# Experts' up projection: weights as the stationary operand, streamed per tile through two buffers

## The chip, the cores and the metric

The kernel runs on one core of one Trainium2 chip. The metric is the device time of one execution in microseconds (us). Before the change three runs gave 1207.01, 1208.43 and 1208.88 us; their median is 1208.43.

## The reference, cut to what matters

x is (8, 256, 256), that is 2048 tokens of width 256. Four residual steps follow one another, each gated by a tanh: attention with a 64-wide block mask and 16 heads; a mixture of 8 experts with two of them chosen per token; a second attention with 16 heads of 64; a second feed-forward block with a shared base and low-rank terms per expert. The change touches only the second step:

```
def moe_linear(xf, ids, W):            # W: [E, dout, din], ids: the expert of each row
    out = 0
    for e in range(8):
        out = out + where(ids == e, xf @ W[e].T, 0)
    return out
xn  = rms_norm(x, norm_scale)                      # x here: layer norm of the residual
w, idx = softmax(top_2(xn @ w_router.T))           # two experts a token: 4096 rows
up  = moe_linear(xf, ids, w_up)                    # w_up: (8, 1024, 256)
u, gate = split(up, 2)                             # 512 and 512 wide
h   = u * silu(gate)
down = moe_linear(h, ids, w_down)                  # w_down: (8, 256, 512)
out = sum over the two of down * w, plus x
```

## The kernel before

The program has three parts, one after another, with a barrier of all engines between them. Every matmul here is in 32-bit floats; a plain f32 matmul shows in the trace as two records, each with its own LDWEIGHTS (a load of the stationary operand), a transpose or an fp32r matmul as one.

**Part A** (phase_a, 0 to 322 us) does the first attention and the router for 8 batches, then writes each token's row, by an indirect DMA, into `rows_in`, a table in memory sorted by expert. SyncE's queue carries its loads in program order: x of batch 0, the context of batch 0, the attention weights, the rest of x, and then, after a wait, for each of the 8 experts the up weights (`w_up`, 1 MB, L319) and the down weights (`w_dn`, 0.5 MB, L320). Behind them stand the contexts of batches 1 to 7, `cT` (L325), each issued once TensorE is through with the one before. TensorE reads the context of batch 1 for the job `qk0` (L838), due near the end of batch 0.

**Part B** (experts_program, 322 to 561 us) works through 39 tiles of 128 rows. A tile belongs to one expert; its number is read from the table `exp_tab`. All buffers and PSUM banks of a tile are double, by the tile's parity u. For tile i:

- SyncE loads 128 rows into `xg` (L1035), after reading the first row's number from a table (`value_load`, L1034); it stores y of tile i (L1057) once ScalarE has copied it.
- TensorE transposes x (`turn_x`, L1120), ScalarE copies it scaled into `xgT` (L1074).
- TensorE computes `up` (L1128): x is the stationary operand (two 128x128 blocks, 256 deep), the weights of the tile's expert in `w_up` are the moving one, 512 columns at a time. Four matmuls, eight records; gate half first. The result has tokens on partitions.
- ScalarE takes silu of the gate half (L1080), VectorE multiplies it with the other half into `hh` (L1101).
- TensorE transposes `hh` with four transposes (L1155), VectorE copies the result into `hT` (L1108).
- TensorE computes `down` (L1140): `hT` blocks stationary, `w_dn` moving with 256 columns, four matmuls, eight records. ScalarE copies y (L1093).

TensorE's order in slot i is: transposes of hh(i), `up(i+1)`, `turn_x(i+2)`, `down(i)`. SyncE's in slot i is: `load(i+2)`, `store(i-1)`. ScalarE's: silu(i+1), xT copy (i+2), y copy (i). At the start of part B SyncE also issues the six loads for the next layer (L1046: wq and wk of 1 MB each and four small ones), right behind the first two loads of rows. All 8 experts' weights lie in on-chip memory from part A on, and TensorE begins part B with one wait for them.

**Part C** (phase_c, 561 us to the end) is the second attention and the last feed-forward block. Its first work is to split wq and wk, loaded in part B. It is not touched.

Of the kernel before, what the change touches and what calls it, by code (L numbers as in the profile page):

```python
# [31 lines left out]
F32 = mybir.dt.float32  # L32
# [6 lines left out]
P = 128  # L39
# [4 lines left out]
NH = 16  # L44
# [119 lines left out]
def build(nc, x, ctxT, g_x, g_f, Wq0, bq0, Wk0, bk0, Wv0, bv0, Wo0, bo0, nscale, w_routerT, w_upT, w_downT,  # L164
          Wq1, Wkv1, Wo1, bo1, wiT, bi, woT, bo3, loraAT, loraB, gate_wT, gate_b, out):
    with ExitStack() as whole:
        whole.enter_context(nc.allow_non_contiguous_dma(reason="small vectors onto partitions"))
        sem = lambda name: whole.enter_context(nc.semaphore(name))
        keep = lambda name, shape, dt=F32: whole.enter_context(nc.sbuf_tensor(name, shape, dt))
        heads_bank = whole.enter_context(nc.psum_tensor("heads_bank", [P, 4, 512], F32))  # L170
        bank = [heads_bank[:, i, :] for i in range(4)]
        bank += [whole.enter_context(nc.psum_tensor(f"bank{i}", [P, 512], F32)) for i in range(4, 8)]
        rows_in = nc.dram_tensor("rows_in", [ROWS_IN, D], F32, kind="Internal").ap()
        rows_out = nc.dram_tensor("rows_out", [ROWS_OUT, D], F32, kind="Internal").ap()

        x_all = keep("x_all", [P, NT, D])
        ident = keep("ident", [P, P])
        gates = keep("gates", [P, 4])
        ns = keep("ns", [P, DC])
        gap = keep("gap", [P, NT])  # L180
        mix = keep("mix", [P, 2, NT])
        pos_all = keep("pos_all", [P, 2, NT], U32)
        base = keep("base", [P, E])
        row_tab = keep("row_tab", [1, 40], I32)
        exp_tab = keep("exp_tab", [1, 40], I32)
        nhalf = keep("nhalf", [P, TT])


        w = dict(wq=keep("wq1", [P, DC, NH * HD1]), wk=keep("wk1", [P, DC, NH * HD1]), gb=keep("gb1", [P, E]),
                 crow1=keep("crow1", [P, D]), crow3=keep("crow3", [P, D]), bi=keep("bi1", [P, FC]))  # L190

        moe_loaded = sem("moe_loaded")
        pads_done = sem("pads_done")
        scattered = sem("scattered")
        tables_done = sem("tables_done")
        mixes_done = sem("mixes_done")

        w1_loaded = sem("w1_loaded")
        with ExitStack() as experts:
            w_up = experts.enter_context(nc.sbuf_tensor("w_up", [P, E * DC * 2 * HID], F32))  # L200
            w_dn = experts.enter_context(nc.sbuf_tensor("w_dn", [P, E * HC * D], F32))
            tab, tab2 = (experts.enter_context(nc.sbuf_tensor(n, [P, 40 * E], F32)) for n in ("tab", "tab2"))
            small = experts.enter_context(nc.sbuf_tensor("small", [P, 160], F32))
            w_up_v = w_up[:].rearrange("p (e c h) -> p e c h", e=E, c=DC)
            w_dn_v = w_dn[:].rearrange("p (e c h) -> p e c h", e=E, c=HC)
            phase_a(nc, locals())
            phase_b(nc, locals())
        phase_c(nc, locals())


def phase_a(nc, v):
# [7 lines left out]
    with ExitStack() as ctx:  # L219
# [84 lines left out]
        def _(sp):  # L304
# [11 lines left out]
            sp.wait_ge(wo_loaded, 16 * 2 * G0)  # L316
            sp.wait_ge(x_loaded, 16)
            for e in range(E):
                sp.dma_start(v["w_up_v"][:, e], v["w_upT"][e].rearrange("(c p) h -> p c h", p=P)).then_inc(moe_loaded, 16)  # L319
                sp.dma_start(v["w_dn_v"][:, e], v["w_downT"][e].rearrange("(c p) d -> p c d", p=P)).then_inc(moe_loaded, 16)  # L320

            def next_context(b):
# [671 lines left out]
def experts_program(nc, v, ctx):  # L994

    bank, ident, ns, row_tab, exp_tab = (v[k] for k in ("bank", "ident", "ns", "row_tab", "exp_tab"))
    w_up, w_dn, rows_in, rows_out = (v[k] for k in ("w_up", "w_dn", "rows_in", "rows_out"))
    sb = lambda name, shape, dt=F32: ctx.enter_context(nc.sbuf_tensor(name, shape, dt))
    sem = lambda name: ctx.enter_context(nc.semaphore(name))
    xg = sb("xg", [P, 2, D])  # L1000
    xgT = sb("xgT", [P, 2, DC * P])
    sg = sb("sg", [P, 2, HID])
    hh = sb("hh", [P, 2, HID])
    hT = sb("hT", [P, 2, HID])
    yy = sb("yy", [P, 2, D])
    loaded = [sem("rows0_loaded"), sem("rows1_loaded")]
    stored = [sem("rows0_stored"), sem("rows1_stored")]


    xT_ready, xT_taken, up_ready, silu_ready, h_ready = (sem(n) for n in (  # L1010
        "moe_xT_ready", "moe_xT_taken", "moe_up_ready", "moe_silu_ready", "moe_h_ready"))
    hT_ready, hT_taken, y_ready, y_taken = (sem(n) for n in ("moe_hT_ready", "moe_hT_taken", "moe_y_ready", "moe_y_taken"))
    X_BANK, U_BANK, GATE_BANK, HT_BANK, Y_BANK = bank[0], bank[1:3], bank[3:5], bank[5:7], bank[7]
    LOOPED = TILES - 3
    assert LOOPED % 2 == 0

# [14 lines left out]
    @block.sync  # L1031
    def _(sp):
        def load(i, u, t):
            row = sp.value_load(row_tab[0:1, bass.ds(i, 1)], min_val=0, max_val=PAD_ROW)  # L1034
            sp.dma_start(xg[:, u, :], rows_in[bass.ds(row, P), :]).then_inc(loaded[u], 16)  # L1035

        load(0, 0, 0)
        load(1, 1, 0)
        w = v["w"]
        for dst, src in ((w["wq"][:], v["Wq1"].rearrange("(c p) n -> p c n", p=P)),  # L1040
                         (w["wk"][:], v["Wkv1"].rearrange("(c p) n -> p c n", p=P)[:, :, 0:NH * HD1]),
                         (w["gb"][:], v["gate_b"].partition_broadcast(P)),
                         (w["crow1"][:], v["bo1"].partition_broadcast(P)),
                         (w["crow3"][:], v["bo3"].partition_broadcast(P)),
                         (w["bi"][:], v["bi"].rearrange("(c p) -> p c", p=P))):
            sp.dma_start(dst, src).then_inc(v["w1_loaded"], 16)  # L1046

        def slot(i, u, t):
            if exists(i + 2):
                sp.wait_ge(xT_ready, i + 1 + 2)  # L1050
                load(i + 2, u, t + 1)
            if later(i):
                store(i - 1, 1 - u)

        def store(i, u):
            sp.wait_ge(y_taken, i + 1 + 2)
            sp.dma_start(rows_out[bass.ds(i * P, P), :], yy[:, u, :]).then_inc(stored[u], 16)  # L1057

        tiles(sp, slot)
        store(TILES - 1, (TILES - 1) % 2)  # L1060
        for u in range(2):
            sp.wait_ge(stored[u], 16 * (1 + (TILES + 1 - u) // 2))

    @block.scalar
    def _(act):
        for k in (xT_ready, xT_taken, up_ready, silu_ready, h_ready, hT_ready, hT_taken, y_ready, y_taken):
            act.sem_inc(k, 2)
        for k in stored:
            act.sem_inc(k, 16)
# [27 lines left out]
    @block.vector  # L1097
    def _(dve):
        def gated(i, u):
            dve.wait_ge(silu_ready, i + 1 + 2)  # L1100
            dve.tensor_tensor(hh[:, u, :], U_BANK[u][:], sg[:, u, :], ALU.mult).then_inc(h_ready, 1)  # L1101

        gated(0, 0)

        def slot(i, u, t):
            dve.wait_ge(hT_ready, i + 1 + 2)
            dve.wait_ge(y_ready, i - 1 + 2)
            dve.tensor_copy(hT[:, u, :], HT_BANK[u][:]).then_inc(hT_taken, 1)  # L1108
            if exists(i + 1):
                gated(i + 1, 1 - u)  # L1110

        tiles(dve, slot)

    @block.tensor
    def _(pe):
# [4 lines left out]
                ins = pe.transpose(X_BANK[:, c * P:c * P + P], xg[:, u, c * P:c * P + P], ident[:])  # L1120
            ins.then_inc(xT_ready, 1)

        def up(i, u, e):
            pe.wait_ge(xT_taken, i + 1 + 2)
            pe.wait_ge(h_ready, i - 1 + 2)
            for half, o in ((1, GATE_BANK[u]), (0, U_BANK[u])):
                for c in range(DC):
                    ins = pe.matmul(o[:], xgT[:, u, c * P:c * P + P],  # L1128
                                    w_up[:, bass.ds(e * (DC * 2 * HID) + (c * 2 * HID + half * HID), HID)],
                                    start=c == 0, stop=c == DC - 1)  # L1130
            ins.then_inc(up_ready, 1)

        def expert(i):
            return pe.value_load(exp_tab[0:1, bass.ds(i, 1)], min_val=0, max_val=E - 1)

        def down(i, u, e):
            pe.wait_ge(hT_taken, i + 1 + 2)
            pe.wait_ge(y_taken, i + 2)
            for c in range(HC):
                ins = pe.matmul(Y_BANK[:, 0:D], hT[:, u, c * P:c * P + P],  # L1140
                                w_dn[:, bass.ds(e * (HC * D) + c * D, D)], start=c == 0, stop=c == HC - 1)
            ins.then_inc(y_ready, 1)

        pe.wait_ge(v["moe_loaded"], 16 * 2 * E)
        pe.wait_ge(y_taken, 2)
        turn_x(0, 0, 0)
        up(0, 0, expert(0))
        turn_x(1, 1, 0)

        def slot(i, u, t):  # L1150
            e, e1 = expert(i), expert(i + 1) if exists(i + 1) else None
            pe.wait_ge(h_ready, i + 1 + 2)
            pe.wait_ge(hT_taken, i - 1 + 2)
            for c in range(HC):
                ins = pe.transpose(HT_BANK[u][:, c * P:c * P + P], hh[:, u, c * P:c * P + P], ident[:])  # L1155
            ins.then_inc(hT_ready, 1)
            if exists(i + 1):
                up(i + 1, 1 - u, e1)
            if exists(i + 2):
                turn_x(i + 2, u, t + 1)  # L1160
            down(i, u, e)
# [765 lines left out]
```

## Time and profile before

| | us |
|---|---|
| median of three runs | 1208.43 |
| the profiled execution | 1205.96 |
| its span, first to last instruction | 1204.2 |
| TensorE busy in the span | 1048.7 (87%) |
| VectorE, ScalarE, GpSimd busy | 693.6, 500.3, 196.6 |
| mean granted TensorE clock | 0.95 of full |

The page of the profile gives shares of the whole span, so it is to be read together with a table by stretch, as the three parts have different limits. The times of single instructions come from the timeline. A matmul's duration there includes its way through the array, so that consecutive matmuls overlap: what one costs is read from the distance between starts. The same holds for weight loads. Consecutive instructions of one kind are merged in a timeline row, with their count, the start of the first and the time from there to the end of the last.

### The profile page before, as it was taken

What the parts mean: (1) busy time and instruction counts of PE and PEld (TensorE: products, weight loads), DVE (VectorE), ACT (ScalarE), POOL (GpSimd) and SP (SyncE); (2) the same over time, 40 slices, a digit from 0 to 9 for tenths busy, and PEclk for the clock granted to TensorE, in tenths of its full rate; (3) what the DMA queues carried; (4) which work ended last, traced back from release to release, by engine and by line L of the source; (5) the groups of instructions that cost most, each with busy time, mean ns of one, the idle gap of its engine ahead of it and who ended that gap; (6) DMA issues with size and microseconds to landing.
All of it is one profiled execution on the core that took longest, in us unless ns stands there. A gap on an engine that the chain in (4) does not pass through costs nothing. (4 is left out here: it accounts for less than half of the span.)

```text
span 1204.2 us, 23723 instructions
## 1 busy us (share of the span) xinstructions
PE 1048.7 (87%) x7658; PEld 794.2 (66%) x7659; DVE 693.6 (58%) x1596; ACT 500.3 (42%) x1665; POOL 196.6 (16%) x252
## 2 busy tenths in 40 slices
PE   2588888886299999995689999999999999999987
PEld 2466666664156666663577788787887878878765
DVE  3456676764322222223577677776867778676653
ACT  1577667762022222223354453444434344353312
POOL 4304443434200000003240101101001110000000
PEclk9899899987599999998799999999999999999998
DMA  8800000000311111112400000101001010000000
GB/s 260 291 10 28 26 19 21 26 15 35 132 50 46 44 44 48 44 48 78 154 25 4 27 1 1 36 0 35 0 0 35 0 35 0 8 2 1 10 9 10
DMA packets 38866, 49.84 MB, mean 41 GB/s; under 512 B 6528, under 2 KB 33536, under 8 KB 38816
## 3 DMA queue, kind: packets, MB, share of 16 engines
q1 hardware_dynamic: 34352, 40.28, 10.1%
q0 software_dynamic: 3120, 8.52, 2.2%
q10 hardware_dynamic: 1344, 0.40, 0.2%
q8 instruction: 29, 0.48, 0.2%
q14 instruction: 21, 0.17, 0.0%
HBM read 36.60 MB, written 12.58 MB: 41 GB/s over the span
## 5 line engine op out<-in xcount | busy, mean ns | idle before, releaser
L1448 ACT ACTIVATE prob<-heads_bank,nmax 128x256 f32<-128x256 f32 x256 | 119.8, 476 | 142.2 <-DVE nmax L1692 142.2
L1128 PE MATMUL heads_bank<-w_up,xgT 128*128 x236 | 110.6, 606 | 0.8 <-ACT xgT L1074 0.8
L1101 DVE TENSOR_TENSOR hh<-heads_bank,sg 128x512 f32<-128x512 f32 x39 | 27.0, 692 | 141.0 <-ACT sg L1080 141.0
L512 ACT ACTIVATE prob<-heads_bank,nmax 128x128 f32<-128x128 f32 (+1 forms) x256 | 104.2, 433 | 9.4 <-DVE nmax L719 9.4
L1698 DVE COPY wv<-heads_bank 128x512 f32<-128x512 f32 x128 | 87.6, 685 | 10.3 <-PE heads_bank L1837 9.4
L1692 DVE TENSOR_REDUCE nmax<-heads_bank 128x2 f32<-128x512 f32 x128 | 82.0, 682 | 17.8 <-PE heads_bank L1848 16.5
L1837 PE MATMUL heads_bank<-ident,prob 128*128 128x128 f32 x512 | 84.5, 288 | 2.3 <-DVE wv L1698 2.3
L1837 PEld LDWEIGHTS heads_bank<-ident,prob 128*128 128x128 f32 x512 | 54.0, 141 | 36.5 <-issue 20.4
L1128 PEld LDWEIGHTS heads_bank<-w_up,xgT 128*128 128x128 f32 x236 | 44.4, 195 | 49.7 <-issue 49.7
L1140 PE MATMUL bank<-w_dn,hT 128*128 x312 | 73.9, 380 | 0.9 <-DVE hT L1108 0.9
L1861 PE MATMUL heads_bank<-wv,V 128*64 128x256 f32 x512 | 70.3, 396 | 0.0
L1423 ACT ACTIVATE pre<-pre 128x256 f32<-128x256 f32 x64 | 26.7, 418 | 95.8 <-DVEq L1648 95.8
L1311 POOL TENSOR_SCALAR lnw<-mv 128x2 f32<-128x2 f32 x16 | 3.6, 223 | 377.0 <-DVE mv L1490 220.3
L1603 DVE TENSOR_TENSOR qk_lo<-bank,qk_hi 128x512 fp32r<-128x512 f32 x64 | 44.2, 691 | 30.5 <-ACT qk_hi L1406 29.4
L1140 PEld LDWEIGHTS bank<-w_dn,hT 128*128 128x128 f32 x312 | 56.3, 190 | 7.6 <-issue 1.6
L1819 PE MATMUL bank<-wd,hT 128*128 128x256 f32 x256 | 59.0, 385 | 2.4 <-DVE hT L1582 2.4
L1794 PE MATMUL bank<-wo,wk 128*128 128x256 f32 x256 | 58.0, 379 | 0.6 <-DVE xp L1622 0.6
L512 ACT ACTIVATION_READ_ACCUMULATOR prob<-heads_bank,nmax 128x1 f32 x256 | 55.9, 218 | 0.0
L1819 PEld LDWEIGHTS bank<-wd,hT 128*128 128x128 f32 x256 | 48.4, 193 | 9.0 <-issue 2.8
L718 DVE TENSOR_REDUCE nmax<-heads_bank 128x2 f32<-128x256 f32 x64 | 26.9, 420 | 46.5 <-PE heads_bank L924 45.9
L1794 PEld LDWEIGHTS bank<-wo,wk 128*128 128x128 f32 x256 | 47.5, 190 | 6.9 <-DVE xp L1622 1.0
L1448 ACT ACTIVATION_READ_ACCUMULATOR prob<-heads_bank,nmax 128x1 f32 x256 | 52.0, 203 | 0.0
(300 smaller groups left out, 2716.5 us busy)
## 6 DMA issues: line engine op xcount, KB each, us to landing
w_up<-w_upT SPq DMA_DIRECT2D x8, 1024.0 KB, 14.1
xg<-rows_in SPq DMA_DIRECT2D x39, 128.0 KB, 2.0
rows_out<-yy SPq DMA_DIRECT2D x39, 128.0 KB, 1.7
w_dn<-w_downT SPq DMA_DIRECT2D x8, 512.0 KB, 12.2
cT<-ctxT SPq DMA_DIRECT2D x8, 256.0 KB, 2.8
cT_raw<-ctxT SPq DMA_DIRECT2D x8, 256.0 KB, 2.7
out<-ob SPq DMA_DIRECT2D x8, 256.0 KB, 2.1
x_all<-x SPq DMA_DIRECT2D x1, 1792.0 KB, 12.7
```

The source lines that it names most:

```text
L512: return act.activation(prob[:, s % NPT, c0:c1], S_BANK[s % G0][:, c0:c1], ACT.Exp, bias=nmax[:, s // G0 % 2, t, s % G0:s % G0 + 1], accum ...
L1101: dve.tensor_tensor(hh[:, u, :], U_BANK[u][:], sg[:, u, :], ALU.mult).then_inc(h_ready, 1)
L1128: ins = pe.matmul(o[:], xgT[:, u, c * P:c * P + P], w_up[:, bass.ds(e * (DC * 2 * HID) + (c * 2 * HID + half * HID), HID)], start=c == 0, ...
L1140: ins = pe.matmul(Y_BANK[:, 0:D], hT[:, u, c * P:c * P + P], w_dn[:, bass.ds(e * (HC * D) + c * D, D)], start=c == 0, stop=c == HC - 1)
L1448: ins = act.activation(prob[:, s % 4, t * S:t * S + S], S_BANK[s % 2][:, t * S:t * S + S], ACT.Exp, bias=nmax[:, s % 4, t:t + 1], accum_ou ...
L1603: dve.tensor_tensor(qk[1][:, p % 2, :], r[:], qk[0][:, p % 2, :].bitcast(F32), ALU.subtract).then_inc(taken, 1)
L1692: dve.tensor_reduce(nmax[:, (s + h) % 4, :], S_BANK[h][:].rearrange("p (t k) -> p t k", t=TT), AX.X, ALU.max, negate=True).then_inc(nmax_r ...
L1698: dve.tensor_copy(pT[:, (s - 2) % NPT1, :], T_BANK[:]).then_inc(pT_taken, 1)
L1794: ins = mm(r[:, 0:D], oTn[:, g, t * P:t * P + P], wo[:, g, :], start=g == 0, stop=g == NP1 - 1)
L1819: ins = mm(r[:, 0:D], hT[:, c, t * P:t * P + P], wd[:, c, :], start=c == 0, stop=c == FC - 1)
L1837: ins = pe.transpose(o[:, kt * S + t * P:kt * S + t * P + P], p[:, t * S + kt * P:t * S + kt * P + P], ident[:])
L1861: ins = mm(O_BANK[HD1 * j:HD1 * j + HD1, 0:S], V[:, g // 2 % 2, kt, g % 2 * P + HD1 * j:g % 2 * P + HD1 * j + HD1], pT[:, (2 * g + j) % NP ...
```

## The change

Three things change together. The roles in `up` are exchanged: the weights of the tile's expert become the stationary operand, one 128x128 block per matmul, and x (128 columns) the moving one, so that the result comes out already transposed, with hidden units on partitions. It takes 16 matmuls for the former four. The transposes of `hh`, the copy behind them and their two PSUM banks are gone; VectorE's product is written to `hT` at once. And the up weights are no longer resident: part A does not load them, and in part B SyncE loads the 1 MB of a tile's expert into one of two buffers, two tiles ahead, when `up` of the tile that used this buffer is done. The two first are loaded as part B begins; the six loads of the next layer are moved from there to SyncE's slot 37 of 0 to 38 (LOOPED is 36).

```diff
@@ phase_a, SyncE
             for e in range(E):
-                sp.dma_start(v["w_up_v"][:, e], v["w_upT"][e].rearrange("(c p) h -> p c h", p=P)).then_inc(moe_loaded, 16)
                 sp.dma_start(v["w_dn_v"][:, e], v["w_downT"][e].rearrange("(c p) d -> p c d", p=P)).then_inc(moe_loaded, 16)
@@ experts_program
+    w_up = sb("w_up", [P, 2, DC, 2 * HID])
-    hh = sb("hh", [P, 2, HID])
+    w_loaded, w_free = [sem("w_up0_loaded"), sem("w_up1_loaded")], sem("w_up_free")
-    X_BANK, U_BANK, GATE_BANK, HT_BANK, Y_BANK = bank[0], bank[1:3], bank[3:5], bank[5:7], bank[7]
+    X_BANK, U_BANK, GATE_BANK, Y_BANK = bank[0], bank[1:3], bank[3:5], bank[7]
@@ SyncE
+        def weights(i, u):
+            e = sp.value_load(exp_tab[0:1, bass.ds(i, 1)], min_val=0, max_val=E - 1)
+            sp.dma_start(w_up[:, u], v["w_upT"][bass.ds(e, 1)].rearrange("e (c p) h -> p (e c) h", p=P)).then_inc(w_loaded[u], 16)
+
         load(0, 0, 0)
+        weights(0, 0)
         load(1, 1, 0)
-        w = v["w"]
-        for dst, src in ((w["wq"][:], v["Wq1"].rearrange("(c p) n -> p c n", p=P)),
...
-            sp.dma_start(dst, src).then_inc(v["w1_loaded"], 16)
+        weights(1, 1)
+
+        def next_layer():
+            w = v["w"]
+            for dst, src in ((w["wq"][:], v["Wq1"].rearrange("(c p) n -> p c n", p=P)),
...
+                sp.dma_start(dst, src).then_inc(v["w1_loaded"], 16)
 
         def slot(i, u, t):
             if exists(i + 2):
                 load(i + 2, u, t + 1)
             if later(i):
                 store(i - 1, 1 - u)
+            if exists(i + 2):
+                sp.wait_ge(up_ready, i + 1 + 2)
+                sp.sem_inc(w_free, 1)
+                weights(i + 2, u)
+            if isinstance(i, int) and i == LOOPED + 1:
+                next_layer()
@@ VectorE
         def gated(i, u):
             dve.wait_ge(silu_ready, i + 1 + 2)
-            dve.tensor_tensor(hh[:, u, :], U_BANK[u][:], sg[:, u, :], ALU.mult).then_inc(h_ready, 1)
+            dve.wait_ge(y_ready, i - 1 + 2)
+            dve.tensor_tensor(hT[:, u, :], U_BANK[u][:], sg[:, u, :], ALU.mult).then_inc(h_ready, 1)
         def slot(i, u, t):
-            dve.wait_ge(hT_ready, i + 1 + 2)
-            dve.wait_ge(y_ready, i - 1 + 2)
-            dve.tensor_copy(hT[:, u, :], HT_BANK[u][:]).then_inc(hT_taken, 1)
             if exists(i + 1):
                 gated(i + 1, 1 - u)
@@ TensorE
-        def up(i, u, e):
+        def up(i, u, t):
             pe.wait_ge(xT_taken, i + 1 + 2)
+            pe.wait_ge(w_loaded[u], t * 16 + 16)
             pe.wait_ge(h_ready, i - 1 + 2)
             for half, o in ((1, GATE_BANK[u]), (0, U_BANK[u])):
-                for c in range(DC):
-                    ins = pe.matmul(o[:], xgT[:, u, c * P:c * P + P],
-                                    w_up[:, bass.ds(e * (DC * 2 * HID) + (c * 2 * HID + half * HID), HID)],
-                                    start=c == 0, stop=c == DC - 1)
+                for n in range(HC):
+                    for c in range(DC):
+                        k = half * HID + n * P
+                        ins = pe.matmul(o[:, n * P:n * P + P], w_up[:, u, c, k:k + P],
+                                        xgT[:, u, c * P:c * P + P], start=c == 0, stop=c == DC - 1)
             ins.then_inc(up_ready, 1)
         def down(i, u, e):
-            pe.wait_ge(hT_taken, i + 1 + 2)
+            pe.wait_ge(h_ready, i + 1 + 2)
-        pe.wait_ge(v["moe_loaded"], 16 * 2 * E)
+        pe.wait_ge(v["moe_loaded"], 16 * E)
         def slot(i, u, t):
-            e, e1 = expert(i), expert(i + 1) if exists(i + 1) else None
-            pe.wait_ge(h_ready, i + 1 + 2)
-            pe.wait_ge(hT_taken, i - 1 + 2)
-            for c in range(HC):
-                ins = pe.transpose(HT_BANK[u][:, c * P:c * P + P], hh[:, u, c * P:c * P + P], ident[:])
-            ins.then_inc(hT_ready, 1)
+            e = expert(i)
             if exists(i + 1):
-                up(i + 1, 1 - u, e1)
+                up(i + 1, 1 - u, t + u)
```

## Rows read from the trace of the kernel before

**Rows 1.** The page, busy time by engine: us, share of the span, instructions.

```profile
PE 1048.7 (87%) x7658; PEld 794.2 (66%) x7659; DVE 693.6 (58%) x1596; ACT 500.3 (42%) x1665; POOL 196.6 (16%) x252
```

**Rows 2.** Busy time of each engine by stretch; the first row names the columns.

```profile
core 0: us, PE busy (x) PEld busy (x) DVE busy (x) ACT busy (x) POOL busy (x), PEclk, DMA share, GB/s
...
50.00:60.00 10.00, 4.41 (x14) 3.38 (x14) 0.80 (x4) 1.23 (x3) 5.02 (x7) 0.66 0.32 109
60.00:322.00 262.00, 199.89 (x2230) 147.63 (x2230) 166.34 (x499) 158.19 (x614) 96.24 (x111) 0.89 0.08 27
...
332.00:546.00 214.00, 212.81 (x805) 131.33 (x804) 51.19 (x74) 54.63 (x147) 0.00 (x0) 1.00 0.14 45
```

**Rows 3.** Timeline of one expert tile: start us, us, engine, line, operation, count.

```profile
448.69 1.89 PE L1140 MATMUL bank<-w_dn,hT 128*128 x8
...
450.42 0.60 PE L1155 MATMUL bank<-ident,hh 128*128 128x128 f32 x4
450.69 0.37 ACT L1093 COPY yy<-bank 128x256 f32<-128x256 f32 x1 [0.83 <-PE bank L1140]
450.86 1.88 PE L1128 MATMUL bank<-w_up,xgT 128*128 x4
...
451.26 0.36 SPq L1057 DMA_DIRECT2D rows_out<-yy  x1
...
454.29 0.38 PE L1120 MATMUL heads_bank<-ident,xg 128*128 128x128 f32 x2
```

**Rows 4.** Part A, matmuls of 8 columns (L878): their weight loads, durations and one group.

```profile
L878 PEld LDWEIGHTS bank<-wr,x2T x64: 186/192/338, 103.1 to 304.6; 128*128 128x128 f32 x64
...
103.06 0.97 PEld L878 LDWEIGHTS bank<-wr,x2T 128*128 128x128 f32 x8 [0.44 <-DVE oTn L632]
```

**Rows 5.** Timeline of part C: first and last of nine fp32r matmuls of 256 columns.

```profile
701.70 0.27 PE L1752 MATMUL bank<-x3T_hi,wi_hi 128*128 128x256 f32 x1
...
702.65 0.28 PE L1752 MATMUL bank<-x3T_lo,wi_hi 128*128 128x256 f32 x1
```

**Rows 6.** SyncE's loads of rows: all (ns, min/median/max), and the first two on the timeline.

```profile
L1035 SPq DMA_DIRECT2D xg<-rows_in x39: 332/336/362, 322.3 to 539.8; - x39
...
322.33 1.47 SPq L1035 DMA_DIRECT2D xg<-rows_in  x2
```

**Rows 7.** The page's DMA issues (KB each, us to landing), and GB/s in fortieths of 321 to 345 us.

```profile
xg<-rows_in SPq DMA_DIRECT2D x39, 128.0 KB, 2.0
...
wq<-Wq SPq DMA_DIRECT2D x1, 1024.0 KB, 5.5
...
hT<-wiT SPq DMA_DIRECT2D x1, 1024.0 KB, 4.8
...
GB/s 0 0 0 22 195 10 292 55 389 382 423 416 382 423 430 423 141 131 209 157 120 0 55 164 0 0 0 0 27 0 0 0 0 14 219 0 135 84 0 0
```

**Rows 8.** Timeline of the first expert tile's up projection.

```profile
326.08 6.47 PE L1128 MATMUL heads_bank<-w_up,xgT 128*128 x8 [0.82 <-ACT xgT L1074]
```

**Rows 9.** Timeline of the last tile: up projection, VectorE's product, down projection.

```profile
549.79 3.60 PE L1128 MATMUL heads_bank<-w_up,xgT 128*128 x8
...
554.06 0.69 DVE L1101 TENSOR_TENSOR hh<-heads_bank,sg 128x512 f32<-128x512 f32 x1 [3.38 <-ACT sg L1080]
...
556.43 1.99 PE L1140 MATMUL bank<-w_dn,hT 128*128 x8 [0.87 <-DVE hT L1108]
```

**Rows 10.** Part A from 41 to 59 us: timeline, and the landing of the context loads (us).

```profile
41.46 4.63 SPq L325 DMA_DIRECT2D cT<-ctxT  x1
...
44.53 0.63 ACT L481 COPY xnT<-bank 128x512 f32<-128x512 f32 x1
...
46.97 0.27 PE L910 MATMUL bank<-ident,prob 128*128 128x128 f32 x1
...
54.99 2.04 PE L838 MATMUL bank<-xnT,wq 128*128 128x256 f32 x4 [7.75 <-DMA cT<-ctxT]
...
DMA to landing us min/median/max: 2.6/2.8/13.4
```

More of the change, by code:

```diff
@@ L199, in build @@
         with ExitStack() as experts:
-            w_up = experts.enter_context(nc.sbuf_tensor("w_up", [P, E * DC * 2 * HID], F32))
             w_dn = experts.enter_context(nc.sbuf_tensor("w_dn", [P, E * HC * D], F32))
@@ L203, in build @@
             small = experts.enter_context(nc.sbuf_tensor("small", [P, 160], F32))
-            w_up_v = w_up[:].rearrange("p (e c h) -> p e c h", e=E, c=DC)
             w_dn_v = w_dn[:].rearrange("p (e c h) -> p e c h", e=E, c=HC)
@@ L996, in experts_program @@
     bank, ident, ns, row_tab, exp_tab = (v[k] for k in ("bank", "ident", "ns", "row_tab", "exp_tab"))
-    w_up, w_dn, rows_in, rows_out = (v[k] for k in ("w_up", "w_dn", "rows_in", "rows_out"))
+    w_dn, rows_in, rows_out = (v[k] for k in ("w_dn", "rows_in", "rows_out"))
     sb = lambda name, shape, dt=F32: ctx.enter_context(nc.sbuf_tensor(name, shape, dt))
     sem = lambda name: ctx.enter_context(nc.semaphore(name))
+    w_up = sb("w_up", [P, 2, DC, 2 * HID])
     xg = sb("xg", [P, 2, D])
@@ L1007, in experts_program @@
     stored = [sem("rows0_stored"), sem("rows1_stored")]
+    w_loaded, w_free = [sem("w_up0_loaded"), sem("w_up1_loaded")], sem("w_up_free")
     xT_ready, xT_taken, up_ready, silu_ready, h_ready = (sem(n) for n in (
         "moe_xT_ready", "moe_xT_taken", "moe_up_ready", "moe_silu_ready", "moe_h_ready"))
-    hT_ready, hT_taken, y_ready, y_taken = (sem(n) for n in ("moe_hT_ready", "moe_hT_taken", "moe_y_ready", "moe_y_taken"))
-    X_BANK, U_BANK, GATE_BANK, HT_BANK, Y_BANK = bank[0], bank[1:3], bank[3:5], bank[5:7], bank[7]
+    y_ready, y_taken = sem("moe_y_ready"), sem("moe_y_taken")
+    X_BANK, U_BANK, GATE_BANK, Y_BANK = bank[0], bank[1:3], bank[3:5], bank[7]
     LOOPED = TILES - 3
@@ L1035, in load @@
             sp.dma_start(xg[:, u, :], rows_in[bass.ds(row, P), :]).then_inc(loaded[u], 16)
+        def weights(i, u):
+            e = sp.value_load(exp_tab[0:1, bass.ds(i, 1)], min_val=0, max_val=E - 1)
+            sp.dma_start(w_up[:, u], v["w_upT"][bass.ds(e, 1)].rearrange("e (c p) h -> p (e c) h", p=P)).then_inc(w_loaded[u], 16)
         load(0, 0, 0)
+        weights(0, 0)
         load(1, 1, 0)
-        w = v["w"]
-        for dst, src in ((w["wq"][:], v["Wq1"].rearrange("(c p) n -> p c n", p=P)),
[L1041 to L1045, printed above, removed]
-            sp.dma_start(dst, src).then_inc(v["w1_loaded"], 16)
+        weights(1, 1)
+        def next_layer():
+            w = v["w"]
+            for dst, src in ((w["wq"][:], v["Wq1"].rearrange("(c p) n -> p c n", p=P)),
+                             (w["wk"][:], v["Wkv1"].rearrange("(c p) n -> p c n", p=P)[:, :, 0:NH * HD1]),
+                             (w["gb"][:], v["gate_b"].partition_broadcast(P)),
+                             (w["crow1"][:], v["bo1"].partition_broadcast(P)),
+                             (w["crow3"][:], v["bo3"].partition_broadcast(P)),
+                             (w["bi"][:], v["bi"].rearrange("(c p) -> p c", p=P))):
+                sp.dma_start(dst, src).then_inc(v["w1_loaded"], 16)
         def slot(i, u, t):
@@ L1065, in _ @@
     def _(act):
-        for k in (xT_ready, xT_taken, up_ready, silu_ready, h_ready, hT_ready, hT_taken, y_ready, y_taken):
+        for k in (xT_ready, xT_taken, up_ready, silu_ready, h_ready, y_ready, y_taken):
             act.sem_inc(k, 2)
@@ L1142, in down @@
             ins.then_inc(y_ready, 1)
-        pe.wait_ge(v["moe_loaded"], 16 * 2 * E)
+        pe.wait_ge(v["moe_loaded"], 16 * E)
         pe.wait_ge(y_taken, 2)
         turn_x(0, 0, 0)
-        up(0, 0, expert(0))
+        up(0, 0, 0)
         turn_x(1, 1, 0)
         def slot(i, u, t):
-            e, e1 = expert(i), expert(i + 1) if exists(i + 1) else None
-            pe.wait_ge(h_ready, i + 1 + 2)
-            pe.wait_ge(hT_taken, i - 1 + 2)
-            for c in range(HC):
-                ins = pe.transpose(HT_BANK[u][:, c * P:c * P + P], hh[:, u, c * P:c * P + P], ident[:])
-            ins.then_inc(hT_ready, 1)
+            e = expert(i)
             if exists(i + 1):
-                up(i + 1, 1 - u, e1)
+                up(i + 1, 1 - u, t + u)
             if exists(i + 2):
```

## The prediction

> **What bounds the kernel now.** I read the busy shares first: TensorE has work in 87% of the span [rows 1]. Since that is a mean over three parts, the stretches come next [rows 2]: in the middle one (332 to 546 us, the experts) TensorE is busy 212.81 of 214.00 us at the full clock (1.0, 2.4 GHz), so there a tile costs what its matmuls cost. In the first part one stretch stands out, 50 to 60 us, busy 4.41 of 10 us at clock 0.66.
>
> One tile in the order of time [rows 3]: eight matmul records of `up` (two per 32-bit matmul), two transposes of x, eight records of `down`, four transposes of `hh`. The starts give the pitches: `up` (454.29 - 450.86) / 8 = 0.429 us a record for 512 columns, the `hh` transposes (450.86 - 450.42) / 4 = 0.109, the x transposes the same, `down` (450.42 - 448.69) / 8 = 0.216 for 256 columns. Sum: 3.43 + 0.22 + 1.73 + 0.44 = 5.82 us a tile.
>
> **The change on TensorE.** `up` becomes 16 matmuls of 128 columns, 32 records, and every record has a 128x128 load of its own. The moving side needs 0.109 each (the transposes have the same 128 columns of 32 bits). The load side shows where eight matmuls of only 8 columns each have a full 128x128 f32 load: the eight loads take 0.97, the last one 0.19 of it, so seven steps of (0.97 - 0.19) / 7 = 0.111 [rows 4]. A load's own duration of 0.19 is thus not its pitch. And since 256-column records run at 0.216, and not at 0.216 + 0.111, loads lie beside streams. Where a stream of about 0.107 and a load meet in each record, the fp32r projections give (702.65 - 701.70) / 8 = 0.119 [rows 5]. Lower end 0.109, upper end 0.119; I take 0.112, as the operands here are the plain f32 ones. `up` is then 32 x 0.112 = 3.58 (+0.15), the `hh` transposes go (-0.44), and what TensorE must do in a tile falls to 3.58 + 0.22 + 1.73 = 5.53 us. Alone this would be worth 0.29 us a tile, 11 us in all. The removed `hT` copy of VectorE lay beside TensorE's work and brings nothing.
>
> The Trainium skill (TensorE: Matmul & The Clock Gate, Back-to-back issue gap) says that a sustained stream of load and matmul pairs of 128 columns runs at about 81 ns where the streaming alone would be 56. By that ratio, as an estimate, a record here would take 0.109 x 81 / 56 = 0.158 and the forecast would rise by some 26 us; [rows 5], with 0.119 at a like stream, speak against it.
>
> **The added wait.** The weights of tile i+2 go into the buffer that `up(i)` has read, and SyncE issues them behind `store(i-1)`, which waits for ScalarE's copy of y(i-1). `down(i-1)` comes after `up(i)` and the x transposes in TensorE's order. With U the start of the last `up(i)` record: x transposes and `down` until its last record, 0.11 + 0.22 + 7 x 0.216 = 1.84; from there (448.69 + 1.51 = 450.20) to the copy at 450.69, 0.49; copy 0.37; from its end at 451.06 to the store's issue at 451.26, 0.20; the issue 0.36 [rows 3]. That is U + 3.26. Then a wait, a semaphore step, and reading the expert number: two loads in a row on SyncE take 1.47, of which 2 x 0.34 is issuing, so 0.79 lies between [rows 6]; with the two extra steps 0.95. The weights are issued at U + 4.2.
>
> How long 1 MB takes is in the landings: 4.8 and 5.5 us for two loads of that size, the second with rows in front of it [rows 7]. I take 4.9, since here only a small store is in front. Lower end: the transfer alone at 423 GB/s is 2.5, and a 128 KB load lands after 2.0, of which 0.3 is transfer, so 4.2. Upper end 5.5. TensorE resumes 0.05 later, and its first load has no matmul to hide under, 0.10. So `up(i+2)` starts at U + 4.2 + 4.9 + 0.15 = U + 9.25. Without the wait it would start at U + 2.06 (x transposes, `down`) + 3.47 (the other `up`) + 2.06 = U + 7.59. The wait therefore ends last, and two tiles take 9.25 + 31 x 0.112 = 12.72 us, 6.36 a tile instead of 5.82. TensorE idles 0.83 us a tile; queued behind its wait are the x transposes, `down` and the next tile, and behind them ScalarE and VectorE, which have slack. SyncE's own next load and store are behind the weights' issue and fit: 0.36 + 1.4 + 1.3 us of 6.36.
>
> **The same step at the start.** The first weights are now loaded when the experts begin. Load 0 is issued at 322.33, the weights one step later, where load 1 stood, at 323.46 [rows 6]; landing and start at 323.46 + 4.9 + 0.15 = 328.5. Before, `up(0)` started at 326.08 [rows 8]: 2.4 us later. The clock was low in that first group, 6.47 us for eight records against 8 x 0.429 + 0.16 = 3.6 at full clock; I carry the loss over, 2.9. U0 = 328.5 + 3.47 + 2.9 = 334.9. `up(1)` follows ScalarE's silu and xT copy, about 1.85 later, at 336.7, with its last record at 340.2; `up(2)` starts at 342.3 without a wait, last record 345.8. From there two chains: `up(3)` at 340.2 + 9.25 = 349.5, `up(4)` at 345.8 + 9.25 = 355.0, and 17 steps of 12.72 later `up(38)` at 571.3, its last record at 574.7. `down(38)` waits for VectorE's product, which ends 1.95 after U (554.06 + 0.69 = 554.75, with the last `up` record at 549.79 + 7 x 0.429 = 552.8 [rows 9]); last record at 574.7 + 2.15 + 1.51 = 578.4. Before it was 556.43 + 1.51 = 557.9 [rows 9]. **The experts part: +20.5 us.** The loads for the next layer (2 MB, 5.0 us at 423 GB/s), moved to SyncE's slot 37, sit in front of the last two stores; they have some 9 us. I charge 0.5, with 0 and 3 as ends.
>
> **What the removed loads give back.** In the first part 8 MB of `w_up` leave SyncE's queue. The load of the context for batch 1 stands behind them: it is issued at 41.46, its issue takes 4.63, and it lands 13.4 after; TensorE stands from 46.97 to 54.99, a 7.75 us wait ended by exactly this transfer, and then runs the eight matmuls of `qk0` at half clock, the first four in 2.04 instead of about 4 x 0.216 + 0.16 = 1.0 [rows 10]. With only 4 MB ahead (10 us at 423 GB/s from 18 us on) the context lands long before 47. What is late next is ScalarE's copy of xT, done at 44.53 + 0.63 = 45.2, before TensorE gets there. Gain 7.75, and up to 2 x 1.0 more if the clock stays up; ends 6 (VectorE's statistics for later batches, which now fill the hole, come into the path) and 9.5. I take 9.0.
>
> **Sum.** -9.0 + 20.5 + 0.5 = +12.0. The profiled execution took 1205.96 us (span 1204.2), so 1218 on its scale. The median of the runs is 1208.43, 2.5 higher, so the forecast is **1220 us**.
>
> **Rivals.**
> - *The weights land sooner.* At the lower end, 4.2 us, the period is 6.01 and the experts part costs 0.35 x 38 = 13 us less: **1207**. For it: nothing else is on the queue. Against: no 1 MB row is under 4.8. The Trainium skill (DMA: Bandwidth & Descriptors, Anatomy of one DMA) has 2.0 us plus bytes over 436 GB/s for the software path, 4.4 us for this size; as an estimate that gives 1211. Chance 0.08.
> - *The wait never ends last* (the faster side): this needs the landing 9.25 - 7.59 = 1.66 us sooner, 3.2 us after the issue, or an issue as much earlier. Then the period is 5.53: 37 x 0.29 = 10.7 less than before, start +2.4 and -0.6, end -1.4, the first part -9, next layer +0.5: **1189**. For it: the transfer alone is 2.5 us. Against: the 128 KB load already needs 2.0. The mechanism decides from a landing at 4.3 on, where the sum is nil: 12.0 / 19 = 0.6 us sooner than forecast. Chance 0.04.
> - *The clock falls in the new holes.* The first part, where TensorE is busy 199.89 of 262 us, has a mean clock of 0.89 [rows 2]. If the experts, then busy 5.53 / 6.36 = 87% of the time, lose half as much, their mean clock is 0.95 and 0.05 x 240 = 12 us of work come late, of which the wait hides a part: **1230**. Against: the holes are under 2 us. Chance 0.11.
> - *Loads pace `up`.* If half of each load stays uncovered, a record costs 0.109 + 0.055 = 0.164, `up` 5.1 and a period (9.25 + 5.1) / 2 = 7.18: **1250**. If loads of 0.19 ran one after another, TensorE alone needs 8.03 a tile: about 1282. Against both: [rows 4, 5]. Chance 0.07 together.
> - The forecast itself: 0.70.
>
> **Range and chances.** Unknown sizes around the forecast: landing -13 to +11, issue point +-0.3 us (+-5), record 0.109 to 0.119 (-2 to +4), phase A +3 to -0.5, the end +2.5. The range 1204 to 1238 leaves out the no-wait case, the load-paced cases and a corner of the others. A difference under 0.2% (2.4 us) is what a measurement of this kernel can't tell from none. Faster by more: 0.04 and half of the soon-landing cases and tails, 0.10. Within: 0.09. Slower: 0.81.
>
> **What would show it.** After: L1128's records 0.112 apart; in steady tiles a hole of 1.2 to 2 us in every second tile or about 0.8 in each, ended by the transfer into `w_up`, with 12.7 us between landings into one buffer; weights issued 4.2 us after the last `up` record and landing 4.9 later; no hole at 47 us; the experts part ending near 570 on the new scale (578 less 9, against 561). It is wrong if the holes are absent, if the records are more than 0.12 apart, or if the 47 us hole stays.

## The result and the profile after

The changed kernel takes 1221.89 us (median of four runs, 1218.69 to 1223.19), beside 1207.72 for the kernel before, measured with it: ratio 1.0123, interval 1.0098 to 1.0147. The forecast was 1220 and slower. The profiled execution took 1218.69 us (span 1216.8, before 1204.2), 12.7 more than the profiled one of before.

The account goes by part. I take the first load of SyncE's queue in each part as its start. In the kernel before, part B starts at 322.33 [rows 6]; part C starts with this row of its timeline (start us, duration us, engine, line, operation):

```profile
560.96 0.40 SPq L1263 DMA_DIRECT2D cT_raw<-ctxT  x1
```

And these are the starts of part B and part C on the timeline of the changed kernel:

```profile
314.06 0.36 SPq L1033 DMA_DIRECT2D xg<-rows_in  x1
...
573.89 0.39 SPq L1270 DMA_DIRECT2D cT_raw<-ctxT  x1
```

| | before | after | difference | predicted |
|---|---|---|---|---|
| part A | 322.33 | 314.06 | -8.3 | -9.0 |
| part B, experts | 238.63 | 259.83 | +21.2 | +20.5 and +0.5 |
| part C | 643.24 | 642.9 | -0.3 | 0 |
| span | 1204.2 | 1216.8 | +12.6 | +12.0 |

The page of the changed kernel, busy time and two of its DMA issues (KB each, us to landing):

```profile
PE 1040.6 (86%) x8438; PEld 857.4 (70%) x8439; DVE 666.7 (55%) x1557; ACT 500.3 (41%) x1665; POOL 196.4 (16%) x252
...
w_up<-w_upT SPq DMA_DIRECT2D x39, 1024.0 KB, 4.9
xg<-rows_in SPq DMA_DIRECT2D x39, 128.0 KB, 3.9
```

TensorE's busy time fell by 8 us against [rows 1], though the kernel is slower: a smaller busy sum says nothing where the engine now waits. How long it is idle, the table by stretch shows, with the columns of [rows 2]: stretch, length, busy time of PE, PEld (TensorE's weight loads), DVE (VectorE), ACT (ScalarE) and POOL (GpSimd), clock, DMA share, GB/s.

```profile
50.00:60.00 10.00, 6.69 (x69) 4.47 (x67) 5.16 (x15) 6.71 (x26) 5.17 (x7) 0.83 0.00 1
...
322.00:560.00 238.00, 213.18 (x1574) 196.08 (x1574) 25.59 (x37) 54.66 (x147) 0.00 (x0) 1.00 0.59 201
```

In part B TensorE is idle 24.8 of 238 us, where before it was idle 1.2 of 214 [rows 2], and its clock stays at full. Two tiles in the order of time, from the timeline of the changed kernel, show what the holes wait for:

```profile
549.40 0.37 ACT L1105 COPY yy<-bank 128x256 f32<-128x256 f32 x1 [0.92 <-PE bank L1152]
549.79 3.83 PE L1141 MATMUL heads_bank<-xgT,w_up 128*128 128x128 f32 x32 [0.51 <-DMA w_up<-w_upT]
549.95 0.35 SPq L1069 DMA_DIRECT2D rows_out<-yy  x1
551.22 0.39 SPq L1037 DMA_DIRECT2D w_up<-w_upT  x1
...
553.46 0.38 PE L1130 MATMUL heads_bank<-ident,xg 128*128 128x128 f32 x2
553.67 1.89 PE L1152 MATMUL bank<-w_dn,hT 128*128 x8
...
555.68 0.37 ACT L1105 COPY yy<-bank 128x256 f32<-128x256 f32 x1 [0.83 <-PE bank L1152]
556.22 2.02 PE L1141 MATMUL bank<-xgT,w_up 128*128 128x128 f32 x16 [0.65 <-issue]
556.25 0.35 SPq L1069 DMA_DIRECT2D rows_out<-yy  x1
```

The chain reads downwards: y of a tile is copied (549.40), its store is issued (549.95), only then are the next weights of the free buffer issued (551.22), and 5.00 us later, at 556.22, TensorE starts the tile that needs them, after a hole of 0.65. The 32 records at 549.79 end before the x transposes at 553.46: 3.67 / 32 = 0.115 a record with the start after the hole, 0.112 between the others. Over tiles 3 to 38 the weights are issued 4.09 to 4.17 us after the start of the last record of the `up` that freed their buffer, TensorE starts 4.9 to 5.4 after the issue, and two tiles take 12.5 to 13.0 us. From tile 10 to 38 a tile takes 6.39 us, forecast 6.36.

The hole of part A is gone. The timeline of the changed kernel around 47 us, to be read against [rows 10]:

```profile
17.83 8.76 SPq L317 DMA_DIRECT2D w_dn<-w_downT  x8
38.70 0.37 SPq L322 DMA_DIRECT2D cT<-ctxT  x1
...
47.64 0.27 PE L907 MATMUL bank<-ident,prob 128*128 128x128 f32 x1
47.74 1.03 PE L835 MATMUL bank<-xnT,wq 128*128 128x256 f32 x4
48.61 1.03 PE L835 MATMUL bank<-cT,wk 128*128 128x256 f32 x4
```

The context of batch 1 is issued in 0.37 us instead of 4.63, and its eight matmuls follow without a wait, at full clock (1.03 for four, before 2.04).

### The profile page after: what moved, and what is told of

The parts are those of the page before. It is cut to its first block and busy times, and to the rows that moved or that the text cites. A ratio compares the mean times of both kernels' runs of the same rounds, so it can differ in the third digit from the quotient of the medians.

```text
span 1216.8 us, 25193 instructions
## 1 busy us (share of the span) xinstructions
PE 1040.6 (86%) x8438; PEld 857.4 (70%) x8439; DVE 666.7 (55%) x1557; ACT 500.3 (41%) x1665; POOL 196.4 (16%) x252
## 5 line engine op out<-in xcount | busy, mean ns | idle before, releaser
L1114 DVE TENSOR_TENSOR hT<-heads_bank,sg 128x512 f32<-128x512 f32 x39 | 27.0, 692 | 230.2 <-ACT sg L1092 230.2
L1141 PE MATMUL heads_bank<-xgT,w_up 128*128 128x128 f32 x944 | 114.6, 279 | 5.5 <-issue 3.9
L1141 PEld LDWEIGHTS heads_bank<-xgT,w_up 128*128 128x128 f32 x944 | 110.3, 194 | 10.8 <-issue 10.5
L1141 PE MATMUL bank<-xgT,w_up 128*128 128x128 f32 x304 | 38.5, 280 | 23.2 <-issue 22.3
L1141 PEld LDWEIGHTS bank<-xgT,w_up 128*128 128x128 f32 x304 | 35.4, 191 | 30.2 <-issue 29.0
L509 ACT ACTIVATION_READ_ACCUMULATOR prob<-heads_bank,nmax 128x1 f32 x256 | 55.8, 218 | 0.0
```

The costliest lines, as they stand in the source:

```text
L509: return act.activation(prob[:, s % NPT, c0:c1], S_BANK[s % G0][:, c0:c1], ACT.Exp, bias=nmax[:, s // G0 % 2, t, s % G0:s % G0 + 1], accum ...
L1141: ins = pe.matmul(o[:, n * P:n * P + P], w_up[:, u, c, k:k + P], xgT[:, u, c * P:c * P + P], start=c == 0, stop=c == DC - 1)
```

## The experiments

Two theories are tested. Theory W: a tile's time is set by the way of its weights, issue point (behind the store) plus landing; the exchange of roles costs TensorE nothing; part A gains because a small load no longer stands behind 8 MB. Theory T: the traffic or the many weight loads pace TensorE. Each ratio is against the kernel before on the same chip.

**e1_early.** The issue point alone.

```diff
         def slot(i, u, t):
...
-            if later(i):
-                store(i - 1, 1 - u)
             if exists(i + 2):
                 sp.wait_ge(up_ready, i + 1 + 2)
                 sp.sem_inc(w_free, 1)
                 weights(i + 2, u)
+            if later(i):
+                store(i - 1, 1 - u)
```

> The changed kernel, but SyncE issues the weights of tile i+2 ahead of the store of tile i-1, as soon as up(i) is done; nothing else differs. Theory (the wait is issue point plus landing): the weights are issued some 1.3 us after the start of the last up record instead of 4.16, land 4.9 later, so up(i+2) could start at U + 6.4, earlier than the U + 7.6 that TensorE needs anyway. No hole is left, the period is 5.53 to 5.6 us a tile, and the time falls by 37 x 0.83 = 31 us to about 1191 us, under both kernels. Rival (the traffic itself, 1 MB a tile into on-chip memory, slows or paces TensorE, wherever it is issued): the period stays at 6.2 us or more and the time over 1212 us.

Measured: 1190.41 us, ratio 0.9857 (0.9839 to 0.9875). Its timeline, one tile:

```profile
400.59 0.38 PE L1130 MATMUL heads_bank<-ident,xg 128*128 128x128 f32 x2
400.81 1.89 PE L1152 MATMUL bank<-w_dn,hT 128*128 x8
...
401.63 0.38 SPq L1037 DMA_DIRECT2D w_up<-w_upT  x1
402.53 3.73 PE L1141 MATMUL heads_bank<-xgT,w_up 128*128 128x128 f32 x32
...
406.11 0.38 PE L1130 MATMUL heads_bank<-ident,xg 128*128 128x128 f32 x2
...
408.05 1.95 PE L1141 MATMUL bank<-xgT,w_up 128*128 128x128 f32 x16
```

And its busy times from 350 to 540 us:

```profile
350.00:540.00 190.00, 190.00 (x1445) 182.83 (x1444) 24.15 (x35) 51.17 (x137) 0.00 (x0) 1.00 0.69 234
```

The weights are issued at 401.63 and needed 6.42 us later; they land 4.9 after their issue, so nothing waits. TensorE is busy 190.00 of 190 us while 234 GB/s arrive, more than the 201 of the changed kernel, and a record still takes (406.11 - 402.53) / 32 = 0.112. A tile is 408.05 - 402.53 = 5.52 us. T falls: more traffic in less time, and no record is slower. Moving one instruction in SyncE's order removes the whole wait.

**e2_context_first.** The kernel before, part A's queue alone reordered.

```diff
-            for e in range(E):
-                (w_up and w_dn of expert e)
             next_context(0)
+            for e in range(E):
+                (w_up and w_dn of expert e)
             with sp.Fori(1, B - 1) as b:
                 next_context(b)
```

> The kernel before, with the one change that SyncE issues the context of batch 1 ahead of the 16 loads of the experts' weights. Theory (the first part gained because this load no longer stands behind 8 MB): the 7.75 us hole at 47 us is gone, the experts part begins 8 to 9 us earlier, 1199 us in all, without any weight being removed. Rival (it is the traffic of the 8 MB, not the order, that costs; or the hole moves to the context of batch 2, which now stands behind the weights): another hole of several us between 50 and 80 us, and 1204 us or more.

Measured: 1201.85 us, ratio 0.995 (0.9931 to 0.9969). Two rows of its timeline:

```profile
47.23 1.03 PE L837 MATMUL bank<-xnT,wq 128*128 128x256 f32 x4
...
78.05 1.10 PE L837 MATMUL bank<-xnT,wq 128*128 128x256 f32 x4 [3.52 <-DMA cT<-ctxT]
```

The hole at 47 us is gone with all weights still loaded; but the context of batch 2 now stands behind the weights, and 3.52 us of the hole have moved there. The experiment lies between the two lines drawn beforehand, 5.8 us under the kernel before instead of 8 to 9.

**e8_weights_spread.** The kernel before, with the weights of two experts behind each context of batches 2 to 5.

```diff
-            for e in range(E):
-                (w_up and w_dn of expert e)
             next_context(0)
-            with sp.Fori(1, B - 1) as b:
+            for b in range(1, B - 1):
                 next_context(b)
+                for e in range(2 * b - 2, min(E, 2 * b)):
+                    (w_up and w_dn of expert e)
```

> The kernel before, all weights resident, but the loads of two experts' weights (3 MB) stand behind each of the contexts of batches 2 to 5, instead of all 12 MB ahead of batch 1's or, as in e2_context_first, ahead of batch 2's, where a wait of 3.5 us for the context of batch 2 was left. Theory (the order on SyncE's queue is all that costs in the first part): no wait for a context is left, and the time is that of the kernel before less what the changed kernel gained there, 8 us: 1199.5 us. Rival (the amount of traffic, not its place): no better than e2_context_first, 1202 us.

Measured: 1199.34 us, ratio 0.9925 (0.9903 to 0.9947). No wait for a context is left, and the time is where the changed kernel's gain in part A puts it. Its part B starts at 317.1 us, inside the 312.7 to 317.5 of the kernels that leave these loads out. So that gain was not tied to leaving the weights out: as far as the scatter of part A lets one see, the order alone has it.

**e3_roles_alone.** The kernel before with the roles exchanged, weights resident. The choice of the expert is left out of `up`: every tile takes the weights of expert 0 or 1 by its parity, so the output is not the reference's, but the instructions of `up` and their number are those of the changed kernel.

```diff
-                for c in range(DC):
-                    ins = pe.matmul(o[:], xgT[:, u, c * P:c * P + P],
-                                    w_up[:, bass.ds(e * (DC * 2 * HID) + (c * 2 * HID + half * HID), HID)], ...)
+                for n in range(HC):
+                    for c in range(DC):
+                        ins = pe.matmul(o[:, n * P:n * P + P],
+                                        w_up[:, u * DC * 2 * HID + c * 2 * HID + half * HID + n * P:][:, 0:P],
+                                        xgT[:, u, c * P:c * P + P], ...)
...
-            (transposes of hh, HT_BANK, the copy to hT)
```

> The kernel before with the exchange of roles alone: the weights are stationary, no transposes of hh, all weights resident and loaded in the first part as before. [...] Theory (roles cost TensorE nothing and save the transposes): records of up 0.112 us apart, period 5.53, no holes, 12 to 14 us under the kernel before, 1194 us. Rival (single loads per record pace TensorE in the real mix): more than 0.12 a record, 1208 us or more.

Measured: 1198.69 us, ratio 0.9922 (0.9902 to 0.9942). From its timeline, one tile's `up` and the transposes behind it:

```profile
442.10 3.73 PE L1126 MATMUL heads_bank<-xgT,w_up 128*128 128x128 f32 x32
...
445.68 0.38 PE L1117 MATMUL heads_bank<-ident,xg 128*128 128x128 f32 x2
```

(445.68 - 442.10) / 32 = 0.112, the same as with the stream. From its first load to part C's its part B takes 226.5 us, 12.1 less than the 238.6 before, as expected; the median shows 9 of it, so the expected 1194 was 4 to 5 too low. In the profiled execution part A was 3.2 and part C 2.3 longer than in the kernel before, whose instructions they share. I put that down to the scatter told of at the end; no run shows it.

**e4_stream_alone.** The changed kernel with x stationary and the transposes of `hh` back.

```diff
-                for n in range(HC):
-                    for c in range(DC):
-                        k = half * HID + n * P
-                        ins = pe.matmul(o[:, n * P:n * P + P], w_up[:, u, c, k:k + P], xgT[:, u, c * P:c * P + P], ...)
+                for c in range(DC):
+                    ins = pe.matmul(o[:], xgT[:, u, c * P:c * P + P], w_up[:, u, c, half * HID:half * HID + HID], ...)
...
+            (transposes of hh, HT_BANK, the copy to hT)
```

> The changed kernel with the old roles: x stationary, weights moving, transposes of hh and VectorE's copy are back; the weights still come tile by tile through two buffers, issued behind the store. Theory: the wait alone makes the loss. Its two-tile cycle is issue at U + 4.16 + 0.32 (the last up record is 0.32 longer), 5.05 to TensorE's start, 7 x 0.429 = 3.0 until the last record, 12.5 us, 6.27 a tile against 5.82: 1207.7 - 8.3 + 2.5 + 16.6 + 0.7 = 1219 us. So beside the wait the exchange of roles brings nothing. Rival (the gain of the roles is there beside the wait): 1219 is wrong by the 11 us of the roles, 1230 us or more.

Measured: 1218.76 us, ratio 1.0095 (1.0077 to 1.0113). Its timeline:

```profile
481.99 0.36 SPq L1070 DMA_DIRECT2D rows_out<-yy  x1
483.24 0.39 SPq L1038 DMA_DIRECT2D w_up<-w_upT  x1
...
488.37 3.69 PE L1142 MATMUL heads_bank<-w_up,xgT 128*128 128x512 f32 x8 [0.60 <-DMA w_up<-w_upT]
```

Store, weights behind it, and TensorE 5.13 us after their issue: the same chain, 6.31 us a tile. With 11 us more of TensorE work than the changed kernel it is no slower, for the chain's end, the `up` itself, is 3.0 us long to the last record's start instead of 3.5. Beside the wait the exchange of roles brings nothing.

**e7_old_roles_early.** e4 with the order of e1, the store behind the weights.

> The streaming with the old roles of e4_stream_alone (x stationary, weights moving, transposes of hh), but with the weights issued ahead of the store. Theory: with the wait gone TensorE's own work sets the period again, 5.82 us, so that the exchange of roles, worth nothing beside the wait, is now worth 0.30 x 38 = 11 us: 1190.4 + 11 + 1.5 at the end = 1203 us. Rival (the exchange of roles brings nothing anywhere): 1192 us or less.

Measured: 1199.73 us, ratio 0.9946 (0.9926 to 0.9966). Part B takes 240.5 us from its first load to part C's, a tile 5.82 as before, and e1_early's part B 229.5: the exchange of roles is worth 11.0 us there, once nothing waits. The medians, 1199.73 and 1190.41 from two series, are 9.3 apart, the two ratios 0.0089, which is 10.7 us; the expected 1203 was 3 too high.

**e5_half_weights.** The changed kernel with half the bytes. The other half of the sum over x's width uses the same weights again, so the output is not the reference's.

```diff
-            sp.dma_start(w_up[:, u], v["w_upT"][bass.ds(e, 1)]...
+            sp.dma_start(w_up[:, u, 0:1], v["w_upT"][bass.ds(e, 1), 0:P]...
...
-                        ins = pe.matmul(o[:, n * P:n * P + P], w_up[:, u, c, k:k + P],
+                        ins = pe.matmul(o[:, n * P:n * P + P], w_up[:, u, 0, k:k + P],
```

> The changed kernel, loading half of a tile's up weights (512 KB in place of 1 MB) at the same point of SyncE's order; the second half of the sum over x's width uses the first half's weights again, so the up projection is not the reference's, with the same number of instructions on TensorE. Theory (issue point plus landing): the landing falls from 4.9 to about 3.65 us (512 KB less at 423 GB/s), the issue stays at U + 4.16, the two-tile cycle falls from 12.75 to 11.5, 5.76 a tile, and the time from 1222 to about 1199 us: shorter by half a landing's gain for each tile. Rival (the holes come from SyncE's order alone, whatever the transfer takes): within 5 us of 1222 us.

Measured: 1193.5 us, ratio 0.9893 (0.9869 to 0.9917), 5.57 us a tile. The page of this kernel, the weights' landing:

```profile
w_up<-w_upT SPq DMA_DIRECT2D x39, 512.0 KB, 3.3
```

512 KB less land 1.6 us sooner, not 1.25. With 4.16 + 3.3 + 0.15 = 7.6 from the last record the wait is as long as TensorE's own work between the two (7.59), and a tile falls nearly to 5.53. The issue point stayed where it was, 4.16 us after the start of the last record, so the landing is the other half of the cause, and W holds with its size corrected.

**e6_early_first.** e1 with the weights of tile 0 issued at the end of part A.

```diff
                 sp.dma_start(rows_in[bass.ds(row, P), :], zrow[:]).then_inc(padded, 16)
+            sp.wait_ge(mixes_done, 1)
+            e = sp.value_load(exp_tab[0:1, 0:1], min_val=0, max_val=E - 1)
+            sp.dma_start(v["w_up"][:, 0], v["w_upT"][bass.ds(e, 1)]...).then_inc(v["w_loaded"][0], 16)
             sp.wait_ge(padded, 16 * E)
```

> The early issue of e1_early and, besides, the weights of tile 0 issued at the end of the first part, as soon as the table of experts is written, while SyncE still waits for its stores of padding rows. Theory: up(0) then no longer waits 3.4 us for its weights but follows ScalarE's copy of x, 2.5 us earlier, and nothing else moves: 1188 us, 2 to 3 us under e1_early. Rival: the barrier between the parts comes later by the extra issue, or the transfer delays the first rows of x, and the gain is under 1 us.

Measured: 1187.64 us, ratio 0.9843 (0.9822 to 0.9864). Its timeline:

```profile
310.81 0.41 SPq L337 DMA_DIRECT2D w_up<-w_upT  x1
312.55 1.45 SPq L1038 DMA_DIRECT2D xg<-rows_in  x2
...
316.33 0.66 PE L1134 MATMUL heads_bank<-ident,xg 128*128 128x128 f32 x2 [17.54 <-DMA xg<-rows_in]
```

TensorE starts the x transposes 3.8 us after part B's first issue; in the changed kernel it was 2.2. The rows of x now queue behind the weights, and of the 2.5 us hoped for the trace keeps about 1 (part B 228.5 us against e1_early's 229.5). Whether that shows in the median, the two kernels were run once more side by side:

> e1_early once more, on the same chip as e10_early_first_again, to see the two side by side. By both theories 1190 us.

> e6_early_first once more. Its trace showed the experts part 1.1 us shorter than e1_early's (229.2 against 230.3 us), as the rows of x now stood behind the first weights in the queue. Theory: 1 to 2 us under e9_early_again. Rival: no difference beyond the scatter of the runs, some 1 us.

Measured: 1189.3 us (ratio 0.9847, 0.9825 to 0.9868) and 1189.69 us (0.9853, 0.9832 to 0.9875). No difference, as the rival had it. The version to keep is e1_early, at some 1190 us 1.5% under the kernel before.

## Why the prediction was right

Point by point, by its own steps.

- *Pitch of a record.* 0.112 taken, 0.112 measured, in three kernels. The bound that decided was [rows 4], the same load with a matmul too short to hide anything; the upper end from [rows 5] would have been too high. Its operands are of another type (fp32r), which I take for the reason; no run separates it. The 0.158 estimated in the prediction did not come in any of the three.
- *Issue point.* 4.2 predicted, 4.16 measured. Its terms came from one tile of the timeline [rows 3] and the pitch of two loads [rows 6]; only the 0.16 us for two extra steps had no row, and it held: from the end of the store's issue to the weights' issue 0.92 us pass (550.30 to 551.22), 0.95 predicted. e1 shows that it decides: with the weights at U + 1.15 the wait is gone.
- *Landing.* 4.9 predicted and measured; TensorE starts 4.9 to 5.4 after the issue, so the mean period is 6.39, 0.03 above the forecast. e5 shows that it decides too. The Trainium skill (DMA: Bandwidth & Descriptors, Anatomy of one DMA) has 2.0 us plus bytes over 436 GB/s for its software path, as an estimate 4.4 for 1 MB; this load, issued by SyncE, took 4.9, and the measurement decides.
- *Start of part B.* `up(0)` 2.5 us later than before, counted from the part's start (6.26 against 3.75), 2.4 predicted. The loss to the low clock was over-sized: I carried 2.9 over, and the first 32 records took 5.38 where the full clock gives 3.7, so 1.6.
- *End of part B.* I let `down(38)` wait for VectorE's product. It waited for something else, ScalarE's copy of y(37), which clears the one PSUM bank of y, and started 0.5 us later than predicted. And the last two stores, behind the next layer's 2 MB, took 0.7 us longer to the barrier (2.8 from the end of the last copy, before 2.1), where I had charged 0.5. The row of the wait:

```profile
568.08 0.37 ACT L1105 COPY yy<-bank 128x256 f32<-128x256 f32 x1 [1.13 <-PE bank L1152]
...
568.69 1.99 PE L1152 MATMUL bank<-w_dn,hT 128*128 x8 [0.66 <-ACT yy L1105]
```

That the sum of part B is off by only 0.2 us is luck: `up(4)` started 1.6 us earlier in the part than predicted, most of it the clock loss, charged 1.3 too high; against that stand 34 tiles at 0.03 each (1.1), `down(38)` (0.5) and the barrier (0.2), all charged too low. The prediction's "near 570 against 561" for the end of this part sets the last record of `down(38)` beside the start of part C. Like with like, the last record came at 570.2 us, 569.4 predicted, and part C started at 573.9, before at 561.0.
- *Part A.* -9.0 predicted, -8.3 in this pair of profiles. Part A's program is the same in six profiled kernels (the changed one, e1, e4, e5, e7, e9); their part B starts at 312.7 to 317.5, mean 315.4, against 322.3 and 325.6 in the two with the old part A. That is 8.5, with a scatter of 2 to 3 us from one execution to the next, so the 9.0 is confirmed no closer than that, nor its split into 7.75 of wait and the rest of clock. e2 and e8 show the cause, the order on the queue.
- *Rivals.* The clock rival fell: the granted clock is 1.00 from 322 to 560 us, with holes of up to 1.7 us in it. Paced loads fell with e3 and e1. The no-wait case did not happen, but e1 made it: 1190, and the prediction had worked it out at 1189.

What the prediction did not weigh is that its largest term, the wait, hung on one line's place. It priced that place rightly and named the wait's terms, but the no-wait rival was given only a faster landing or an earlier issue of unnamed origin.

## What to carry to other kernels

A double buffer that is refilled from memory is only as good as the moment its refill is issued: take, for each buffer, last read to issue, issue to landing, landing to first use, and compare the sum with the work that lies between; here 4.2 + 4.9 + 0.15 against 7.6, and moving the issue ahead of a store that waits turned a loss of 14 us into a gain of 17. Large loads that nobody needs soon belong behind small ones that somebody does, and spread, as what queues behind them waits for their transfer: here 256 KB behind 12 MB took 4.63 us to issue and landed 13.4 us later, where the median of these loads is 2.8 [rows 10]. When a change lowers an engine's work and adds a wait, judge both alone: beside the wait the saved work was worth nothing, without it 11 us.

## What was not expected of the hardware

- With 128x128 f32 loads in every record TensorE ran its weight-load side 182.83 of 190 us and the matmul side all of it, at 0.112 us a pair, and the 234 GB/s written into on-chip memory beside it did not change that pitch (e1; the same 0.112 at 48 GB/s in e3).
- 1 MB lands 4.9 us after its issue, 512 KB 3.3, 128 KB 2.0 [rows 7], all from SyncE: between the first two some 330 GB/s, less than the 423 of a running stream.
- Part A's length differs by up to 5 us between executions of the same instructions, more than the experts' part (229.1 and 229.5 in e9 and e1). A good part of it goes with TensorE's clock. The stretch from 60 to 300 us in e1_early (part B starts at 317.5) and in e9_early_again (312.7), columns as in [rows 2]:

```profile
60.00:300.00 240.00, 196.48 (x2163) 145.48 (x2161) 151.41 (x430) 153.52 (x593) 91.07 (x107) 0.90 0.07 23
...
60.00:300.00 240.00, 193.19 (x2164) 143.24 (x2162) 153.90 (x449) 151.66 (x588) 92.10 (x107) 0.91 0.07 23
```

As many matmul records keep TensorE busy 3.3 us longer where the granted clock is lower, of 4.8 us between the two starts of part B. Why one execution was granted less than the other, no run shows.
